# Two graph-attention layers on one core: reordered turns at the start, the layer change, layer two and the end

**Profiler page.** One profiled execution on the slowest core, in us unless ns is written; L12 is line 12 of the kernel. 1 busy time (PEld: TensorE's weight loads), 2 busy tenths in 40 slices (PEclk: granted clock), 3 DMA queues, 4 the chain that ended last, 5 costly groups with the idle time before them and its releaser, 6 DMA issues.

```text
span 272.8 us, 6821 instructions
## 1 busy us (share of the span) xinstructions
PE 254.4 (93%) x2385; PEld 227.9 (84%) x2385; DVE 208.1 (76%) x607; ACT 210.6 (77%) x373; POOL 210.8 (77%) x359
## 2 busy tenths in 40 slices
PE   8876999999999999998996999999999999999990
PEld 8766999999999999998785788888888888888880
DVE  2857788888888888889992889988987777687331
ACT  2157788888888888888586999888888988888870
POOL 6579599999999998888849998888888988755110
PEclk9997999999999999999999999999999999999997
DMA  6999757666665541000000001111111011111121
GB/s 136 188 240 191 127 108 115 118 117 104 100 109 71 73 67 29 0 4 1 2 0 0 2 1 42 38 41 38 42 38 38 3 41 41 38 41 38 41 77 43
DMA packets 26532, 17.37 MB, mean 64 GB/s; under 512 B 1664, under 2 KB 26496, under 8 KB 26496
## 3 DMA queue, kind: packets, MB, share of 16 engines
q0 software_dynamic: 8448, 8.39, 21.2%
q1 hardware_dynamic: 17616, 8.46, 11.3%
q10 hardware_dynamic: 432, 0.07, 0.2%
HBM read 21.11 MB, written 4.19 MB: 93 GB/s over the span
## 4 chain that ended last, share of the span: by engine, by line
PE 80%; DVE 6%; DMA 4%; issue 3%; POOL 2%; ACT 2%; SPq 2%; DVEq 0%; POOLq 0%
PE ps L809 21%; PE ps L769 17%; PE ps L794 16%; PE ps L738 6%; PE ps L777 5%; PE ps L756 5%; PE ps L722 5%; PE ps L758 4%; DMA rows<-in_x_dram 4%; DVE logit L423 1%; DVE hn L417 1%; DVE stats L366 1%; SPq L179 1%; ACT prob L606 1%; DVE ahT L438 1%
## 5 line engine op out<-in xcount | busy, mean ns | idle before, releaser
L809 PE MATMUL ps<-h,prob 128*128 128x128 f32 x512 | 60.1, 276 | 0.8 <-issue 0.6
L769 PE MATMUL ps<-hn,prob 128*128 128x128 f32 x512 | 60.6, 277 | 0.0
L794 PE MATMUL ps<-h_parts,ah_parts 128*128 128x512 f32 x192 | 60.3, 422 | 0.2 <-DVE hn L417 0.2
L809 PEld LDWEIGHTS ps<-h,prob 128*128 128x128 f32 x512 | 58.4, 192 | 1.2 <-issue 0.7
L769 PEld LDWEIGHTS ps<-hn,prob 128*128 128x128 f32 x512 | 58.4, 192 | 0.0
L598 ACT ACTIVATE logit<-ps,f_cols 128x512 f32<-128x512 f32 x64 | 42.9, 696 | 16.8 <-PE ps L758 16.0
L258 POOL TENSOR_SCALAR xn<-rows,less_mean,rstd 128x128 f32<-128x128 f32 x120 | 52.7, 452 | 1.1 <-DVE h L448 1.0
L606 ACT ACTIVATE prob<-logit,neg_top 128x512 f32<-128x512 f32 x64 | 45.3, 751 | 3.5 <-DVE neg_top L423 3.5
L423 DVE CUSTOM_DVE_ANT_0 logit<-ps,logit 128x512 f32<-128x512 f32 x64 | 42.4, 684 | 5.7 <-ACT logit L598 5.6
L636 ACT ACTIVATE logit<-ps 128x1024 f32<-128x1024 f32 x32 | 32.5, 1024 | 18.3 <-PE ps L777 18.3
L453 DVE TENSOR_TENSOR logit<-ps,logit 128x1024 f32<-128x1024 f32 x32 | 38.0, 1208 | 9.2 <-ACT logit L636 9.0
(11 more groups left out here) (69 smaller groups left out, 405.4 us busy)
## 6 DMA issues: line engine op xcount, KB each, us to landing
codes<-in_adj_dram POOLq DMA_DIRECT2D x16, 512.0 KB, 5.9
rows<-in_x_dram SPq DMA_DIRECT2D x16, 256.0 KB, 4.4
out_dram<-res SPq DMA_DIRECT2D x16, 256.0 KB, 2.3
W_ext<-in_L_gnn_W_dram ACTq DMA_DIRECT2D x1, 64.0 KB, 2.9
gate<-in_L_gnn_a_dram SPq DMA_DIRECT2D x4, 0.5 KB, 6.6
bias_rows<-in_L_gnn_bias_dram SPq DMA_DIRECT2D x1, 64.0 KB, 9.0
a_cols<-in_L_gnn_a_dram ACTq DMA_DIRECT2D x2, 0.5 KB, 3.8
```

Of the source, the lines that this page charges most:

```text
L769: last = nc.tensor.matmul(psO[:, ci * D:(ci + 1) * D], prob[:, b % 2, c, ci * P:(ci + 1) * P], hn[:, c, :], start=(c == ci == 0), stop=(c ...
L794: nc.tensor.matmul(ps[:, c, :], ah_parts[:, q, left, c * P:(c + 1) * P], h_parts[:, q, right, :], start=(left == right == 0), stop=False, ...
L809: last = nc.tensor.matmul(out1(b)[:, ci * D:(ci + 1) * D], prob[:, b % 2, c, ci * P:(ci + 1) * P], h2[:, b % 4, c, :], start=(c == ci == 0 ...
```

**Starting point.**

| what | before |
|---|---|
| median of 3 runs | 274.1 us (273.17 to 274.82) |
| the profiled execution, its own time | 274.5 us |
| span of its trace | 272.8 us |
| PE busy with matmuls | 254.4 us, 93% |
| PE weight loads | 227.9 us, 84% |
| VectorE (DVE) | 208.1 us, 76% |
| ScalarE (ACT) | 210.6 us, 77% |
| GpSimd (POOL) | 210.8 us, 77% |
| PE's share of the chain that ended last | 80% |

**Reference program.**

```python
def _L0_gnn_ref(input, adj, W, a):
    h = jnp.matmul(input, W)
    f1 = jnp.einsum('bnf,f->bn', h, a[:Fout, 0])
    f2 = jnp.einsum('bnf,f->bn', h, a[Fout:, 0])
    e = jax.nn.leaky_relu(f1[:, :, None] + f2[:, None, :], negative_slope=0.2)
    logits = jnp.where(adj > 0, e, NEG_BIG)
    attention = jax.nn.softmax(logits, axis=1)
    return jax.nn.elu(jnp.matmul(attention, h))

def _L1_gnn_ref(hidden, adj, a0, a1, a2, a3, bias):
    h = hidden
    def e_of(a):
        return _leaky(jnp.einsum('bid,bjd->bij', h * a[:, 0], h))
    alpha = jnp.where(adj == 1, e_of(a0), neg_inf)
    alpha = jnp.where(adj == 2, e_of(a1), alpha)
    ...
    return jnp.einsum('bij,bjd->bid', jax.nn.sigmoid(alpha), h) + bias

h = jnp.maximum(_layernorm(x, axis=-1), 0.0)
x = x + _L0_gnn_ref(h, adj, L0_gnn_W, L0_gnn_a)
h = jnp.maximum(_layernorm(x, axis=-1), 0.0)
x = x + _L1_gnn_ref(h, adj, a0, a1, a2, a3, bias)
```

**Change tried.**

- In turn 0, VectorE makes the leaky sums of the first two banks, then the statistics of batch 3 with their merge, and has the penalty of batch 1 ahead of the feature rows; the statistics of batch 4 stand later. The penalty of batch 2 moves forward in turn 1. GpSimd makes the remainders of batch 2 in turn 0.
- SyncE issues the load of x's batch 3 only when the first statistics are merged, and the layer-two parameters behind batch 7 instead of batch 2. GpSimd waits for them in turn 12 instead of turn 0.
- At the layer change, ScalarE makes the last exponential of layer one's outputs in turn 16, GpSimd makes the split parts of batch 2 behind the sums and a normalisation, and PE weighs batch 0 of layer two before it transposes the next batch.
- In layer two, products writes the penalties of all four banks first and then the twelve passes; from the second batch on it waits for both leaky sums of the batch before. ScalarE watches the codes of a batch one turn ahead, both halves together.
- At the end, the flag is computed before the last weighing. The last batch is weighed into banks 0 to 3 in two halves, and its result is summed and stored in four chunks of 128 rows.
- In the general path, PE's four kinds become a loop, and ScalarE uses one buffer of prob.

The declarations of the new semaphores are left out of the diff.

```diff
--- before.py
+++ after.py
@@ -169,26 +171,30 @@
         @block.sync
         def _(sp):
             for b in range(B):
+                if b >= 3:
+                    sp.wait_ge(mv, b - 2 if b == 3 else b - RING + 1)
                 if b >= RING:
-                    sp.wait_ge(mv, b - RING + 1)
                     sp.wait_ge(x_in[b % RING], 16 * (b // RING))
                 sp.dma_start(batch_rows(b), dram_batch(x_rows, b)).then_inc(x_in[b % RING], 16)
-                if b == 2:
+                if b == 7:
                     with nc.allow_non_contiguous_dma(reason="one number to a partition, once"):
                         for k, g in enumerate((a0, a1, a2, a3)):
                             sp.dma_start(gate[:, k:k + 1], g).then_inc(params_in, 16)
                         sp.dma_start(bias_rows[:, :], bias.rearrange("(o d) -> o d", o=1).to_broadcast([P, D])
                                      ).then_inc(params_in, 16)
-            for b in range(B):
+            for b in range(B - 1):
                 sp.wait_ge(res_sb, b + 1)
                 if b >= 2:
                     sp.wait_ge(stored[b % 2], 16 * (b // 2))
                 sp.dma_start(dram_batch(out_rows, b), res[:, b % 2, :, :]).then_inc(stored[b % 2], 16)
+            for ci in range(C):
+                sp.wait_ge(last_sb, ci + 1)
+                sp.dma_start(out_rows[:, B - 1, ci, :], res[:, 1, ci, :]).then_inc(stored[1], 16)
 
             sp.wait_ge(flag_sb, 1)
             with sp.If(sp.value_load(flag[0:1, 0:1], min_val=0, max_val=1) > 0):
-                for q in range(2):
-                    sp.wait_ge(stored[q], 16 * (B // 2))
+                sp.wait_ge(stored[0], 16 * STORES[0])
+                sp.wait_ge(stored[1], 16 * STORES[1])
                 sp.sem_inc(g_turn, 1)
                 with sp.Fori(0, B) as n:
                     sp.wait_ge(g_res, n + 1)
@@ -307,12 +313,14 @@
             load_adj(3)
             for s in range(-1, 2 * B):
                 t, u = s, s - B
-                if has(t + 1) and t > 0:
+                if has(t + 1) and t > 1:
                     remainders(t + 1)
-                if u >= 0 and has(u + 2):
+                if u > 0 and has(u + 2):
                     high_low(u + 2)
                 if u < 0 and s + 3 >= EARLY:
                     normalise(s + 3)
+                if t == 0:
+                    remainders(2)
                 if has(t - 2):
                     bound_exp(t - 2)
                     add_exp(t - 2)
@@ -320,6 +328,7 @@
                     remainders(1)
                 if s == B:
                     normalise(s + 3)
+                    high_low(2)
                 for n in due(s, 4):
                     deviation(n)
                 if s == B:
@@ -331,7 +340,7 @@
                     load_adj(s + 5)
                 if u in (-2, -1):
                     high_low(u + 2)
-                if t == 0:
+                if t == B - 4:
                     pool.wait_ge(params_in, 16 * PARAMS)
                     pool.wait_ge(bias_sb, 1)
                     nc.gpsimd.tensor_scalar(bias_less1[:, :], bias_rows[:, :], -1.0, 1.0,
@@ -459,6 +468,13 @@
                 if b >= 2:
                     dve.wait_ge(stored[q], 16 * (b // 2))
                 nc.vector.tensor_tensor(flat(res[:, q, :, :]), out1(b), flat(base[:, q, :, :]), ALU.add).then_inc(res_sb, 1)
+
+            def last_result(ci):
+                dve.wait_ge(o_last, ci + 1)
+                if ci == 0:
+                    dve.wait_ge(base_sb, B)
+                    dve.wait_ge(stored[1], 16 * (B // 2 - 1))
+                nc.vector.tensor_tensor(res[:, 1, ci, :], ps[:, ci, 0:D], base[:, 1, ci, :], ALU.add).then_inc(last_sb, 1)
 
             def normalise_early(n):
                 q = n % 2
@@ -499,7 +515,10 @@
                     add_relu(t - 2)
                 if u in (-1, 0):
                     relu_rows(u + 1)
-                if s < B:
+                if s == 0:
+                    moments(3)
+                    merge(3)
+                elif 0 < s < B:
                     for n in due(s, 4):
                         moments(n)
                 if s == B:
@@ -514,6 +533,8 @@
                     transposed_parts(u + 2)
                 if has(t):
                     leaky(t, 2)
+                if t == 0:
+                    penalty(1)
                 if has(t + 1) and 0 <= t < B - 2:
                     feature_rows(t + 1)
                 if has(t):
@@ -521,12 +542,15 @@
                 if t == B - 1:
                     transposed_parts(1)
                     scale_h(t)
-                if s <= B:
+                if s == 0:
+                    moments(4)
+                if 0 <= s <= B:
                     merge(due(s, 4)[-1])
                 if u >= 0 and has(u + 2):
                     transposed_parts(u + 2)
+                if t == 1:
+                    penalty(2)
                 if t in (0, 1):
-                    penalty(t + 1)
                     scale_h(t)
                 if 0 < s < 2 * B - 2:
                     penalty(s + 2)
@@ -542,13 +566,14 @@
                         merge(n)
                 if 2 <= t < B - 1:
                     scale_h(t)
-            result(B - 2)
-            result(B - 1)
-
             dve.wait_ge(watched, 2 * B)
             nc.vector.tensor_reduce(odd[:, :], excess[:, :], AX.X, ALU.max).then_inc(odd_sb, 1)
+            result(B - 2)
             dve.wait_ge(flag_ps, 1)
             nc.vector.tensor_scalar(flag[:, :], psT[0:1, 0:1], 0.0, None, ALU.is_gt).then_inc(flag_sb, 1)
+            for ci in range(C):
+                last_result(ci)
+
             dve.wait_ge(flag_sb, 1)
             with dve.If(dve.value_load(flag[0:1, 0:1], min_val=0, max_val=1) > 0):
                 with dve.Fori(0, B) as n:
@@ -656,14 +681,14 @@
                 if has(t):
                     arguments(t, 0)
                     arguments(t, 1)
-                if has(t - 2):
+                if has(t - 2) and t <= B:
                     outputs(t - 2)
                 if has(t):
                     exponentials(t, 0)
                     arguments(t, 2)
                 if has(t + 2):
                     features(t + 2)
-                if u in (-2, -1, 1):
+                if u in (-2, -1):
                     high(u + 2)
                 if has(t):
                     arguments(t, 3)
@@ -674,17 +699,16 @@
                 if has(u):
                     products(u, 0)
                     products(u, 1)
-                if has(u - 1):
-                    watch(u - 1, 1)
-                if has(u) and u < B - 1:
-                    watch(u, 0)
-                if u >= 0 and u != 1 and has(u + 2):
+                if has(u + 1):
+                    watch(u + 1, 0)
+                    watch(u + 1, 1)
+                if u >= 0 and has(u + 2):
                     high(u + 2)
+                if u == 0:
+                    outputs(B - 1)
                 if has(u):
                     sigmoids(u, 0)
                     sigmoids(u, 1)
-            watch(B - 1, 0)
-            watch(B - 1, 1)
 
             act.wait_ge(flag_sb, 1)
             with act.If(act.value_load(flag[0:1, 0:1], min_val=0, max_val=1) > 0):
@@ -695,7 +719,7 @@
                         act.wait_ge(g_e, KINDS * n + k + 1)
                         nc.scalar.activation(logit[:, :, :], ps[:, 0:C, :], ACT.Relu, scale=4.0).then_inc(g_relu, 1)
                         act.wait_ge(g_leaky, KINDS * n + k + 1)
-                        nc.scalar.activation(prob[:, k % 2, :, :], logit[:, :, :], ACT.Sigmoid,
+                        nc.scalar.activation(prob[:, 0, :, :], logit[:, :, :], ACT.Sigmoid,
                                              scale=SLOPE).then_inc(g_prob, 1)
             act.end_ifs()
 
@@ -774,9 +798,8 @@
 
             def penalise(bank, penalty, cj):
                 for ci in range(C):
-                    last = nc.tensor.matmul(ps[:, bank, ci * P:(ci + 1) * P], penalty[:, ci, cj * P:(cj + 1) * P],
-                                            ident_bf[:, :], start=False, stop=ci == C - 1, skip_group_check=True)
-                return last
+                    nc.tensor.matmul(ps[:, bank, ci * P:(ci + 1) * P], penalty[:, ci, cj * P:(cj + 1) * P],
+                                     ident_bf[:, :], start=ci == 0, stop=False, skip_group_check=True)
 
             def products(b, pair):
                 q = b % 2
@@ -787,13 +810,15 @@
                     if b == 0:
                         pe.wait_ge(leaky0, C * B)
                         pe.wait_ge(hn_sb, B)
-                if b >= 1:
-                    pe.wait_ge(leaky1, 2 * (b - 1) + pair + 1)
+                    else:
+                        pe.wait_ge(leaky1, 2 * b)
+                    for c in range(C):
+                        penalise(c, pen[:, q, :, :], c)
                 for c in (2 * pair, 2 * pair + 1):
                     for left, right in ((0, 0), (0, 1), (1, 0)):
```

(64 more changed lines are left out.)

**Forecast.** TensorE (PE) was taken to bound the kernel by its few waits and instruction lengths. Start 3.3, layer change 2.0, layer-two turns 5.5 and tail 1.7 sum to 12.5 us, giving 261.6 us, between 257.5 and 267.5.

**After the run.** Faster: a run takes 3.7% less time than it did.

| | before | after |
|---|---|---|
| median, same chip | 274.46 us (273.17 to 275.64) | 264.11 us (263.92 to 265.16) |
| ratio after to before | | 0.9632 (95%: 0.958 to 0.9684) |
| the profiled execution / its span | 274.5 / 272.8 us | 263.9 / 262.1 us |
| PE matmuls busy | 254.4 us, 93% | 250.8 us, 96% |
| PE weight loads busy | 227.9 us, 84% | 235.6 us, 90% |

What follows compares the result with a forecast made beforehand.

Steps and rivals of the forecast that it cites:

- The start: First turns: leaky sums and second penalty put ahead of later statistics, counted as 3.3 of 4.2 us of PE's waits.
- The two waits of 2.0 and 2.2 us: First turn: PE waits 2.0 us for the leaky sum and 2.2 us for the second penalty; both should nearly vanish.
- The fear that transfers would take it back: Start: transfers are busy there, so part of the gain may come back as a wait for rows or codes.
- The layer change: PE's 2.2 us wait for a normalised batch goes, as batch 0 is weighed first and GpSimd no longer stalls: 2.0 us.
- The turns of layer two: Grouped penalties leave one change of four: 6.7 us, counted as 5.5 since ScalarE and VectorE must keep up.
- the price of a change: Layer-two turns: each change from passes to penalties costs 0.14 us of a 0.99 us bank; three saved in 16 turns.
- The strongest way to a slower kernel: Layer two: waiting for both leaky sums makes ScalarE and VectorE fall behind, 0.9 us a turn, 276 us; slower overall 0.03.
- The end: Tail: half-wise weighing, quarter sums and small stores save about 1.4 us, the earlier flag perhaps 0.3; 1.7 in all.
- The early flag: Tail: computing the flag earlier saves perhaps 0.3 us.
- The small stores: Tail: counted with half-wise weighing and sums of a quarter as saving about 1.4 us together.

Runs made afterwards that it cites:

- the last three experiments: Ratios to the kernel before, on one chip: whole change again 0.9587; new order of the layer change alone 0.9862; whole change with old layer change 0.9794.

**Why the prediction was right on the whole and wrong in its terms.**

The forecast was 261.6 us, between 257.5 and 267.5, by a sum of 12.5 us. The kernel took 264.1 us where it had taken 274.5: 10.3 us less, within the range. The cause is that PE, which bounds the kernel, waits less, and that the program ends sooner behind its last work. In the two traces, whose spans differ by 10.7 us, the end gave the most, 4.0 us, 2.7 of them by a flag that is computed early; sixteen penalties in a row in place of four times four gave 2.6 in the turns ahead of the last one, the layer change 2.4, and the start 1.6. In another comparison the layer change weighed more. With its old order put back into the new kernel, it took 269.3 us where the new one took 263.5: 5.8 of the 10.9 us gained there hang on that part. The traces of these two show 4.8 us at that place, 3.1 as wait and 1.7 as lower clock; in the other executions with the old order the granted clock was lower still (0.981 to 0.985 where that trace has 0.994). The new order alone brought 3.1 us. The four terms fared like this.

**The start: 3.3 us forecast, about 1.6 in the trace.** The two waits of 2.0 and 2.2 us did nearly vanish, and PE began the second batch's arguments 3.35 us sooner. The step that failed was to add up the waits as if nothing else held PE. The very next piece of work, the features of batch 2, write the bank that VectorE reads for hn, the scaled features of batch 0, and so wait for it. In the kernel before, that stood just behind the two waits and cost next to nothing. Now PE reaches it early and waits 1.7 us. The chain after the change, from the view of the chain that ended last:

```profile
19.90 0.79 DVE stats L375 x4
20.82 0.38 DVE mean_var L387 x4
21.21 0.19 DVE inv_total L423
21.43 0.70 DVE hn L426
22.13 0.14 issue
22.27 1.67 PE ps L762 x8
```

It was ScalarE's last exponential of the batch, ended at 21.2 us, and the statistics of batch 4, in front of hn on VectorE and ended at the same time, that set it; by this trace, moving only one of the two would not have brought hn forward. The fear that transfers would take it back was unfounded: in the trace of the new kernel PE waits for none of them there. With the start alone the kernel took 0.9987 of the time (0.9952 to 1.0022), which leaves even the 1.6 us unproven by times.

The clock has a part here as well that the forecast left out. In four of the five traces with the old start, 3.4 to 10.2 us at half clock stand between 19 and 30 us, around the two waits; with the new start one trace of four has such a stretch, of 3.4 us, and without it the kernel is 0.7 to 1.1 us further ahead. Whether the new order makes it rarer is not shown by so few.

**The layer change: 2.0 us forecast, 1.9 in the two traces and 0.5 in the turns behind, 3.1 by the times alone and 5.8 within the whole.** The mechanism was right, a wait of 2.2 us that became one of 0.4. What the forecast lacked is PE's clock. In or just behind a wait of 2.2 to 3.5 us at that place, the granted clock fell to half (1.2 instead of 2.4 GHz) for 3.4 us or twice that in traces of four kernels with the old order: the parts at the start, the products and the flag alone, and the new kernel with the old layer change. It lasted 3.4 us in the last and cost 1.7. It did not follow in every execution: neither the first trace of the kernel before nor the one with the chunks alone shows it there. With the new order none of three traces shows it. So the wait can be dearer than its length, in a way that the one profile could not tell. The Trainium skill bears on this in TensorE: Matmul & The Clock Gate, section "HAM oscillation — how this bites in real kernels": in its example, waits for data of about 3 to 5 us between bursts of matmuls send the array back to the lower clock. The trace with the wait of 3.5 us agrees, with the granted clock 0.82 and 0.76 in the windows from 144 to 148 and from 148 to 152 us (the wait ends at 145.25), and 1.00 in the same windows of the new kernel. The shorter waits here went both ways: 2.2 and 2.5 us with a stretch at half clock in two traces, 2.2 us without in two others.

**The turns of layer two: 5.5 us forecast (6.7 at most), 3.2 by the traces, 2.9 alone.** The direction was right: alternating float passes and bf16 penalties costs PE time, and three of four alternations are gone. The size was not, and the place only in part. The step that failed was the price of a change: the forecast set three passes at 1536 columns over 2.4 GHz, 0.64 us, and put the remaining 0.14 us of a bank on the change from passes to penalties. The trace of the kernel after has twelve passes in a row in 2.85 us, the changes at both their ends within it: 0.238 us each, not 0.213. In the middle of the row they are 0.23 apart, so about a third of the supposed gap is in the passes themselves and doesn't go away, and what an alternation really costs is 0.08 us. Most of that stands at the other change, from penalties to passes. The chains of the work that ended last show it by the ends of the matmuls, before:

```profile
255.01 0.24 PE ps L777 x4
255.25 0.75 PE ps L794 x3
```

and after:

```profile
249.82 1.36 PE ps L819 x6
```

Three passes behind penalties take 0.75 us, and three in the middle of a row 0.68: 0.06 to 0.07 more. Four penalties behind passes take 0.24 us, where sixteen start 0.056 apart, 0.22 for four: 0.02 more. A turn fell from 7.93 to 7.73 us, 0.20 or 3.2 us in 16 turns, and the grouped products alone gave 0.9895 (0.9856 to 0.9934), 2.9 us of 277.4. A turn of layer two without transposes fell from 7.53 to 7.29. The Trainium skill gives, in TensorE: Matmul & The Clock Gate, section "Back-to-back issue gap", 518 cycles for 512 columns as the gap of a single matmul, 0.216 us at full clock. That hardly differs from the division, and the trace doesn't agree with it for these passes, which start 0.23 us apart in the middle of a row.

The strongest way to a slower kernel, that both leaky sums of the turn before would be waited for, didn't come: no trace with the grouped products shows PE waiting for them in layer two. They end while PE weighs for 3.6 us.

**The end: 1.7 us forecast, 3.7 to 4.0 measured** (4.0 by the two traces, of which 0.24 are the grouping of the last turn). The last weighing without its wait and with a smaller last sum was sized well: in the kernel with the chunks alone the last sum ended 11.7 us behind the start of the last products, before 12.9. The early flag was taken for 0.3 us; it was worth about 2.7. The step that failed was to take the last store for what ended the kernel. It was the flag: the kernel before ended 5.3 us behind it, and with the chunks alone it still ended 4.9 us behind it. With the flag early, and one whole store as before, the end stood 2.7 us behind the last sum instead of 5.9. The small stores, which the forecast counted among its gains, brought nothing behind the sum: with them and the early flag the end stands 3.1 us behind it. What the time behind a late flag is made of isn't shown in full. The transfers of the last batch are over by 269 us in the kernel before, and what moves behind them, at 269.5 to 271.0 us, are fetches of instructions.

Whether the parts add up can't be told from their times. Multiplied, the ratios of the five parts alone give 0.967, and the whole change gave 0.963 and 0.959 in two comparisons, which their intervals hardly tell apart. That two parts hang together is seen in a trace: the early flag moves ScalarE's watching ahead of the work that the old layer change waits for, and with the flag alone the wait there was 3.3 us and not 2.2, with 6.8 us at half clock beginning in it, while of the 3 us won at the end 1.2 were left in the time. In the new kernel, with the new order of the layer change, the same watching costs no wait of over 0.4 us there.

Two terms too high by 1.7 and 2.3 us and one too low by 2 or more cancelled in good part. That the time fell within the range, 2.5 us from the forecast, is thus partly luck, and says less for the sum than it seems. What stays open is how often the clock falls in the kernel before, and with it how the whole gain divides between the wait and the clock on a given chip.

**What to carry to other kernels.**

Before a wait is counted as won, look at what the bound engine needs next: the gain is the distance to the next thing that isn't ready, and here that halved it. A wait of 2 to 4 us in the middle of PE's program costs its length and at times a stretch at half clock as well, here 1.7 us more in one trace; close such waits first, and look at the granted clock in more than one execution. A branch that every engine takes on a value at the end of the program belongs before the last work, since what follows it can last longer than the last store: here the program ended 4.9 to 5.3 us behind a late flag, and 2.7 to 3.2 us behind its last sum with an early one.

**What the runs showed of the hardware.**

- A row of float passes of 128x512 runs at 0.23 us a pass from start to start, bf16 matmuls of 128x128 at 0.056 and float ones at 0.112, all at full clock.
- What follows a row of float passes, bf16 penalty or weighing, starts 0.23 to 0.24 us after the last pass, hardly later than one pass after another; the first pass behind a bf16 penalty starts after 0.03 us, and the second 0.31 us after the first. One alternation costs 0.08 us in all, 0.06 of it between the last penalty and the second pass.
- The stretches at half clock last 3.4 us in most traces, once 6.8 (at the layer change, with the flag alone) and once 10.2 us (at the start, with the grouped products alone). They stand at the start, at the layer change, at both, or nowhere. The same new kernel, with the same wait of 1.7 us at the start, has one behind it in one trace and none in another: in one comparison the whole change ran at a granted clock of 0.998 to 1.000 and took 263.5 us, in the other at 0.991 to 0.993 and took 264.1. The mean over a span also holds what lies behind PE's last matmul: in the trace of the kernel before, 3.4 of the 6.9 us at half clock stand at 269.4 us and later, where PE has nothing left to do.
- The kernel before took 274.4 to 274.5 us in two of the comparisons and 277.4 us, on another chip, in the third. The granted clock doesn't account for that: executions at 0.989 took 277.3 to 277.7 us there, and at 0.987 to 0.988 273.7 to 274.4 us on the chip of the last three experiments. What does isn't shown.
